# Rows turned by a transposing DMA, output rows added two steps behind the products

### Which function is being tuned?

```python
x = x + gnn(layernorm(x), adj)            # attention, elu
xt = layernorm(x).reshape(8192, 256)
logits = xt @ Wg + bg
top_vals, top_idx = top_k(logits, 2)
g = softmax(top_vals)                     # two gates for each token
for w1, w3, w2, gate in experts:          # W1, W3: 256 x 512, W2: 512 x 256
    y += gate * ((silu(xt @ w1) * (xt @ w3)) @ w2)
x = x + y
```

### Which lines change?

The rows of a tile are split into high and low parts as they were loaded, from SBUF, one step earlier than before; both parts (1024 float16 values in each of 128 partitions) go through one transposing DMA, issued by SyncE from SBUF to SBUF, ahead of the load of a later tile. The first two tiles are still turned on TensorE. The results of `down` lie in four PSUM banks instead of two, and `y_row` adds the rows of tile t - 2 in step t. A tile of 128 rows has one gather and one scatter instead of two.

```diff
-        xhi = [rows[0][:, i, 0:D].bitcast(F16).rearrange("p (k t) -> p k t", k=KD) for i in range(2)]
-        xlo = [rows[0][:, 2 + i, 0:D].bitcast(F16).rearrange("p (k t) -> p k t", k=KD) for i in range(2)]
+        WX = 2 * KD * TP
+        rows16 = rows[0][:].rearrange("p a b -> p (a b)").bitcast(F16)
+        turned = [rows16[:, i * WX:(i + 1) * WX] for i in range(2)]
+        split = [rows16[:, (2 + i) * WX:(3 + i) * WX] for i in range(2)]
+        xhi, xlo = ([b.rearrange("p (j m k t) -> p m k j t", j=2, m=2, k=KD)[:, m] for b in turned] for m in range(2))
+        xhi_rows, xlo_rows = ([b.rearrange("p (j m n) -> p m j n", j=2, m=2)[:, m] for b in split] for m in range(2))
+        xhi_cols, xlo_cols = ([b.rearrange("p (j m n) -> p m j n", j=2, m=2)[:, m] for b in turned] for m in range(2))
...
-        ps_a, ps_b, ps_y = banks[0:2], banks[2:4], banks[4:6]
+        ps_a, ps_b, ps_y = banks[0:2], banks[2:4], banks[4:8]
...
-                    sp.wait_ge(xt_done, t - 3)
+                    sp.wait_ge(xlo_ready, t - 3)
...
-            for t in range(OCT):
+            def turn_rows(t, s, n=2):
+
+                wait_apart(sp, xlo_ready, t + 1)
+                wait_apart(sp, b_done[1], t - 1)
+                to, rows_of = (b[s][:, 0:n * 2 * D].rearrange("p (b t) -> p b t", t=P) for b in (turned, split))
+                sp.dma_start(to, rows_of, transpose=True).then_inc(x_turned_by_dma[s], 16)
+
+            for t in range(5):
                 load_rows(t, t % 4, t < 4, halves(t))
+            for t in range(2, OCT):
+                turn_rows(t, t % 2, halves(t))
+                load_rows(t + 3, (t + 3) % 4, False, halves(t + 3))
             with sp.Fori(1, NSMALL) as o:
                 for k in range(OCT):
-                    load_rows(OCT * o + k, k % 4, size=halves(k))
-            with sp.Fori(MIXED // 4, NT // 4) as i:
-                for s in range(4):
-                    load_rows(4 * i + s, s)
-            for t in range(NT // 4 * 4, NT):
-                load_rows(t, t % 4)
+                    turn_rows(OCT * o + k, k % 2, halves(k))
+                    load_rows(OCT * o + k + 3, (k + 3) % 4, size=halves(k + 3))
+            with sp.Fori(MIXED // 4, (NT - 3) // 4) as i:
+                for k in range(4):
+                    turn_rows(4 * i + k, k % 2)
+                    load_rows(4 * i + k + 3, (k + 3) % 4)
...
-                for j in range(2):
+                for j in range(1 if is_small(t) else 2):
                     v.indirect_dma_start(xg[t % 2][:, j, :], None, out_rows,
                                          bass.IndirectOffsetOnAxis(ap=tokens_of(t)[:, j:j + 1], axis=0),
...
             def scatter(t):
-                for j in range(2):
+                for j in range(1 if is_small(t) else 2):
                     pool.wait_ge(yr_ready[j], t + 1)
                     if is_small(t):
                         pool.wait_ge(yr_ready[1], t + 1)
                     v.indirect_dma_start(out_rows, bass.IndirectOffsetOnAxis(ap=tokens_of(t)[:, j:j + 1], axis=0),
                                          yr[t % 2][:, j, :], None, bounds_check=T - 1,
-                                         oob_is_err=False).then_inc(y_stored[t % 2], 16)
+                                         oob_is_err=False).then_inc(y_stored[t % 2], 32 if is_small(t) else 16)
...
-            def x_high(t, s, first, n=2):
+            def x_high_rows(t, s, s4, i, turns, n=2):
+
+                act.wait_ge(xr_loaded[s4], 16 * (i + 1))
+                after(act, x_turned_by_dma[s], 16 * turns)
+                v.activation(xhi_rows[s][:, 0:n, :], xr[s4][:, 0:n, 0:D], ACT.Copy, scale=XS).then_inc(xhi_ready, 1)
+
+            def x_high(t, s):
                 act.wait_ge(xt_done, t + 1)
-                if not first:
-
-                    act.wait_ge(b_done[1], t - 1)
-                v.activation(xhi[s][:, :, 0:n * P], tokens(ps_xt[:], KD, n), ACT.Copy, scale=XS).then_inc(xhi_ready, 1)
+                v.activation(xhi_cols[s], ps_xt[:].rearrange("p (j n) -> p j n", j=2), ACT.Copy, scale=XS).then_inc(xhi_ready, 1)
...
-                    x_high(t + 2, s, False, n2)
+                    x_high_rows(t + 3, 1 - s, (k + 3) % 4, i + (k + 3) // 4, 2 * i + (k + 1) // 2, n3)
...
-            def x_low(t, s, n=2):
+            def x_low_rows(t, s, s4, n=2):
                 dve.wait_ge(xhi_ready, t + 1)
-                v.scalar_tensor_tensor(out=xlo[s][:, :, 0:n * P], in0=tokens(ps_xt[:], KD, n), scalar=XS,
-                                       in1=xhi[s][:, :, 0:n * P], op0=ALU.mult, op1=ALU.subtract).then_inc(xlo_ready, 1)
+                v.scalar_tensor_tensor(out=xlo_rows[s][:, 0:n, :], in0=xr[s4][:, 0:n, 0:D], scalar=XS,
+                                       in1=xhi_rows[s][:, 0:n, :], op0=ALU.mult, op1=ALU.subtract)\
+                    .then_inc(xlo_ready, 1)
...
-                    dve.wait_ge(yr_ready[0], t - 1)
-                    dve.wait_ge(yr_ready[1], t - 1)
+                    dve.wait_ge(yr_ready[0], t - 2)
+                    dve.wait_ge(yr_ready[1], t - 2)
...
-            def y_row(t, s, n, small=False):
-
+            def y_row(t, k, n, big, small=False):
+
+                s, y = k % 2, k % 4
                 dve.wait_ge(y_done, t + 1)
                 after(dve, y_stored[s], 32 * n)
                 dve.wait_ge(mchain, 4 * t + 4)
+                loaded = [32 * n + 16 * s + 16, 16 * big]
                 for j in range(2):
-                    dve.wait_ge(xg_loaded[j], 32 * n + 16 * s + 16)
+                    if small:
+                        dve.wait_ge(xg_loaded[0], loaded[0])
+                    else:
+                        dve.wait_ge(xg_loaded[j], loaded[j])
                     c, d = (0, slice(j * P, (j + 1) * P)) if small else (j, slice(0, D))
-                    v.scalar_tensor_tensor(out=yr[s][:, c, d], in0=ps_y[s][:, c * D:(c + 1) * D][:, d],
-                                           scalar=gate[s][:, c:c + 1], in1=xg[s][:, c, d], op0=ALU.mult,
+                    v.scalar_tensor_tensor(out=yr[s][:, c, d], in0=ps_y[y][:, c * D:(c + 1) * D][:, d],
+                                           scalar=gate[y][:, c:c + 1], in1=xg[s][:, c, d], op0=ALU.mult,
                                            op1=ALU.add).then_inc(yr_ready[j], 1)
...
-            def step(t, i, k, first=False, more=True, mixed=False, after_small=False):
+            LAG = 2
+
+            def big_tiles(t):
+
+                return t + 1 - min(NSMALL, (t + 1) // OCT)
+
+            def step(t, i, k, bigs, small=False, first=False, more=True, ahead=True, mixed=False):
 
 
                 s = k % 2
-                n1, n2 = (halves(k + 1), halves(k + 2)) if mixed else (2, 2)
-                if more:
-                    x_low(t + 2, s, n2)
-                if not (first and k == 0):
-                    y_row(t - 1, 1 - s, 2 * i + (k - 1) // 2, after_small or (mixed and halves(k - 1) == 1))
+                n1, n2, n3 = (halves(k + d) for d in (1, 2, 3)) if mixed else (2, 2, 2)
+                if ahead:
+                    x_low_rows(t + 3, 1 - s, (k + 3) % 4, n3)
+                if not (first and k < LAG):
+                    y_row(t - LAG, k - LAG, 2 * i + (k - LAG) // 2, bigs, small)
                 if more:
                     meta_copy(t + 2, s, (k + 2) % 4, i + (k + 2) // 4, n=n2)
                 hidden(t + 1, 0, False, n1)
-                slots(t + 1, 1 - s, (k + 1) % 4, first and k == 0, n1 == 1)
+                slots(t + 1, 1 - s, (k + 1) % 4, first and k < LAG, n1 == 1)
...
-            def up(t, s, w, first, n=2):
-                pe.wait_ge(xlo_ready, t + 1)
+            def up(t, s, w, first, n=2, turns=0):
+                if isinstance(turns, int) and turns == 0:
+                    pe.wait_ge(xlo_ready, t + 1)
+                else:
+                    pe.wait_ge(x_turned_by_dma[s], 16 * turns)
...
-            def down(t, s, w, first, n=2):
+            def down(t, s, y, w, first, n=2):
                 pe.wait_ge(hlo_ready[0], t + 1)
                 pe.wait_ge(hlo_ready[1], t + 1)
                 if not first:
-                    pe.wait_ge(yr_ready[0], t - 1)
-                    pe.wait_ge(yr_ready[1], t - 1)
+                    pe.wait_ge(yr_ready[0], t - 3)
+                    pe.wait_ge(yr_ready[1], t - 3)
...
-            def step(t, i, k, w, w_next, first=False, more=True, n=(2, 2, 2)):
+            def step(t, i, k, w, w_next, first=False, n=(2, 2)):
 
 
                 s = k % 2
-                if more:
-                    x_turn(t + 2, (k + 2) % 4, i + (k + 2) // 4, False, n[2])
-                up(t + 1, 1 - s, w_next, False, n[1])
+                up(t + 1, 1 - s, w_next, False, n[1], 2 * i + (k + 1) // 2)
                 if k == UNROLL - 1:
                     load_weights_at(i + 1)
-                down(t, s, w, first and k < 2, n[0])
+                down(t, s, k, w, first, n[0])
```

(107 more changed lines are left out.)

### What does the profiler show before the change?

How to read it: one execution, slowest core, us unless ns; L and a number is a source line. 1 busy time by engine, 2 the same in 40 slices (tenths; PEclk the granted TensorE clock), 3 DMA queues, 4 the chain that set the end, 5 groups by cost and what they waited for, 6 DMA issues and landing times.

```text
span 904.6 us, 23195 instructions
## 1 busy us (share of the span) xinstructions
PE 800.7 (89%) x6536; PEld 691.2 (76%) x6537; DVE 608.7 (67%) x1695; ACT 367.9 (41%) x744; POOL 506.3 (56%) x505
## 2 busy tenths in 40 slices
PE   6798778688885299999999999999999999899993
PEld 5576666566664198898898898989889898789992
DVE  5789988888888664566566565566465575476652
ACT  2566656656563042333343333333333343243330
POOL 4134777877876744555555455455455464464554
PEclk9898999799585599999999999999999999999997
DMA  6254476476363632323333233223233242233221
GB/s 164 66 161 154 153 232 210 123 215 219 104 202 113 229 115 83 107 75 98 103 94 96 80 86 97 78 84 102 70 105 91 59 117 84 65 112 100 76 68 56
DMA packets 76846, 105.02 MB, mean 116 GB/s; under 512 B 20206, under 2 KB 59246, under 8 KB 76786
## 3 DMA queue, kind: packets, MB, share of 16 engines
q1 hardware_dynamic: 56434, 52.63, 21.6%
q0 software_dynamic: 19776, 50.63, 16.5%
q10 hardware_dynamic: 576, 1.07, 0.3%
HBM read 61.50 MB, written 46.45 MB: 119 GB/s over the span
## 4 chain that ended last, share of the span: by engine, by line
PE 30%; DMA 28%; issue 16%; DVE 14%; POOL 5%; ACT 3%; POOLq 1%; SPq 1%; DVEq 1%; ACTq 0%
DMA xs<-out_dram,yidx 12%; DMA out_dram<-xs,yidx 6%; PE bank L1462 5%; PE bank L1463 5%; PE bank L1464 5%; DMA wst<-in_L_ffn_W_dram 4%; PE bank L1357 3%; POOL out_dram L651 2%; PE bank L1489 2%; PE bank L1490 2%; PE bank L1491 2%; DVE wmax L1034 2%; DVE xs L1249 2%; DVE wall L1050 2%; DMA xs<-out_dram,yidx_small 2%
## 5 line engine op out<-in xcount | busy, mean ns | idle before, releaser
L1462 PE MATMUL bank<-rows,wall 128*128 128x256 f16 (+1 forms) x1136 | 300.4, 268 | 7.1 <-DVE xs L1233 7.0
L1464 PE MATMUL bank<-rows,wall 128*128 128x256 f16 (+1 forms) x1136 | 300.2, 268 | 0.0
L1463 PE MATMUL bank<-rows,wall 128*128 128x256 f16 (+1 forms) x1136 | 300.1, 268 | 0.0
L788 ACT ACTIVATE exh<-xs 128x512 f16<-128x512 f32 (+1 forms) x142 | 86.4, 609 | 325.6 <-DVE xs L1233 325.6
L651 POOL DMA_INDIRECT out_dram<-xs,yidx x128 | 129.9, 1015 | 156.5 <-DVE xs L1249 133.8
L642 POOL DMA_INDIRECT xs<-out_dram,yidx x128 | 135.8, 1061 | 80.7 <-DMA out_dram<-xs,yidx 42.6
L589 POOL DMA_INDIRECT disp<-rows,idx x128 | 134.2, 1049 | 54.6 <-issue 54.3
L1249 DVE SCALAR_TENSOR_TENSOR xs<-bank,gate,xs 128x256 f32<-128x256 f32 (+1 forms) x142 | 65.9, 470 | 146.4 <-DMA xs<-out_dram,yidx 124.5
L1489 PE MATMUL bank<-wall,exh 128*128 x540 | 147.3, 273 | 1.7 <-DVE xs L1249 0.8
L1490 PE MATMUL bank<-wall,exh 128*128 x540 | 147.3, 273 | 0.0
L1491 PE MATMUL bank<-wall,uu 128*128 x540 | 147.2, 273 | 0.0
(11 more groups left out here) (206 smaller groups left out, 1157.9 us busy)
## 6 DMA issues: line engine op xcount, KB each, us to landing
wst<-in_L_ffn_W_dram SPq DMA_DIRECT2D x24, 512.0 KB
x1s<-disp SPq DMA_DIRECT2D x36, 260.0 KB, 3.0
xs<-in_x_dram SPq DMA_DIRECT2D x16, 512.0 KB, 5.4
out_dram<-x1s SPq DMA_DIRECT2D x16, 512.0 KB, 5.4
whs<-disp SPq DMA_DIRECT2D x28, 260.0 KB
adjs<-in_adj_dram SPq DMA_DIRECT2D x16, 128.0 KB, 5.7
disp<-rows,idx POOLq DMA_INDIRECT x128, 4.4
xs<-out_dram,yidx POOLq DMA_INDIRECT x128, 2.8
```

The lines of the kernel that those rows point to most:

```text
L1462: v.matmul(dst, hi, xh[:, k, :], start=(k == 0), stop=False)
L1463: v.matmul(dst, hi, xl[:, k, :], start=False, stop=False)
L1464: last = v.matmul(dst, lo, xh[:, k, :], start=False, stop=(k == KD - 1))
```

### How fast was the old version?

| | us |
|---|---|
| time before, median of 3 runs (901.97 to 905.4) | 902.35 |
| the profiled execution, its own time | 906.31 |
| its span in the profile | 904.6 |
| TensorE busy (matmuls) | 800.7, 89% of the span |
| VectorE busy | 608.7, 67% |
| GpSimd busy | 506.3, 56% |
| ScalarE busy | 367.9, 41% |
| TensorE busy from 400 to 800 us | 391.6 of 400 |
| granted TensorE clock from 400 to 800 us | 1.00 |
| the chain that ended last: PE, DMA, issue, DVE, POOL | 30%, 28%, 16%, 14%, 5% |

### What was predicted before the run?

The prediction took TensorE and the loop of gather, add and scatter to bound the expert stage together. From 902 us it took 19 (loop) and 7 (TensorE) and added 5 (DMA traffic): 881 us, range 858 to 922 us.

### What happened to the run time?

The edit cost 0.79% of the run time.

The changed kernel takes 910.17 us, the median of 20 runs, against 902.9 us for the kernel before in as many: a ratio of 1.0079 (95% interval 1.006 to 1.0097). It is slower by about 7 us. The profiled execution of the changed kernel took 912.92 us, and its span is 911.2 us, 6.6 us above the 904.6 us of before.

What follows compares the result with a forecast made beforehand.

Steps and rivals of the forecast that it cites:

- Two things bind the kernel together, TensorE and the loop: Expert stage: TensorE hardly waits (6.8 us in 400), and the loop of gather, add and scatter is just as tight.
- The relief is worth 26 us: Expert stage: 19 us gained in the loop and 7 us on TensorE, 26 us in all.
- 19 from the small tiles' gathers and scatters: Loop: one scatter and one gather fewer per small tile, 2.7 us in eight tiles, over seven such groups 19 us.
- 7 from TensorE at the end: Last 15 tiles, all large and mostly held by TensorE: 0.44 us each without the turn, 6.6 us.
- The turning DMA adds 5 us: DMA engines: 256 KB more per large tile, shared with gathers and scatters whose landing lies in the loop; taken as 5 us.
- the way to the other side: Loop: each gather landing 0.7 us later adds 50 us against 26 gained, about 926 us; chance of slower 0.28.
- Adding two steps behind lets TensorE run on and doesn't shorten the loop: Rows added two steps behind: TensorE runs on while the loop is late, the loop gets no shorter; no size given.
- TensorE seldom waits for a turn: TensorE's products: the turn by DMA has more than a step to land, so waits should be seldom; no size given.
- The range: Whole kernel: 858 to 922 us around 881 us; chances 0.62 faster, 0.10 the same, 0.28 slower.

### Why was the prediction wrong?

The main cause is the traffic of the transposing DMA in the loop of gather, add and scatter. With that DMA left out and all else kept the kernel took 887.5 us (0.9833 of before) instead of 910.2 us (1.0079); with a plain copy of the same bytes in its place it took 899.6 us (0.9968). The change as a whole adds up from the ratios in three steps: TensorE freed of its turns and one gather and scatter for each small tile gave -2.45%, 22 us (880.1 us, with no turn at all and the rows added one step behind); adding two steps behind cost +0.78%, 7 us; the DMA's turn cost +2.46%, 22 us. That these add up to the measured +0.79% is no test, as each step is the difference of two neighbouring runs. But the turn's cost does not hang on the order: with the rows added one step behind it is 1.0033 - 0.9755 = 2.8%, 25 us. And the traces, counted from the first product of the expert stage to the end of the span (591.2 us before), give nearly the same three steps: 23.3 us less, 5.0 us more and 23.4 us more. The longer lag is the least certain of the three, at some 4 to 7 us.

Point by point:

- **Two things bind the kernel together, TensorE and the loop.** Right. With one gather and scatter for a small tile as the only edit, the kernel before gained 0.7% (896.0 us), and TensorE then waited only 0.8 us in 400. With the gathers left out and the turns by DMA kept it took 863.2 us: without the loop TensorE sets the pace.
- **The relief is worth 26 us, 19 from the small tiles' gathers and scatters and 7 from TensorE at the end.** About right as a sum: 22 us, where neither the turn nor the longer lag took anything back. The loop then ran 48 tiles in 372.75 us (381.38 to 754.13 us) instead of 386.05 us, 2.2 us less for eight tiles, where 2.7 us was forecast. The share of 19 us for the small tiles was not to be had alone: with the second gather and scatter of each small tile left out as the only edit the kernel gained 6 us, as TensorE stood right behind the loop; that part needs TensorE's turns to go as well.
- **The turning DMA adds 5 us.** This is the step that failed, a mis-sized term: it was taken as 5 us without a row that gave it, and measured 22 us, 0.32 us for each tile of the loop over 48 tiles; the median gather landed 3.1 us after its issue with the turns and 2.9 us without them. The mechanism had been named, as the way to the other side, with 0.7 us a tile; half of that was enough, because the gain it eats is small.
- **Adding two steps behind lets TensorE run on and doesn't shorten the loop.** It was given no price, a term put at nothing, and it has one. The first addition comes a step later, so the loop, which sets the end, starts later: GpSimd's first scatter stood at 340.0 us instead of 331.8 us, 6.7 us later when counted from the stage's first product. Without the turn the lag of two steps cost 7 us by the medians against a lag of one (5.0 us in the traces: a start 8.0 us later, 3.0 us of it made good), with the turn 4 us. TensorE ended at 888.6 us, as before, and 22.6 us of loop were left behind it instead of 15.4 us.
- **TensorE seldom waits for a turn.** Right: with the turns kept and the gathers gone it waited 1.0 us in 400 for anything, and in the changed kernel at most 1.2 us of its waits ahead of the first products could be for a turn.
- **The range held the time, and the direction was wrong.** 881 us was forecast as the likeliest. With the relief of 22 us confirmed, the two terms that were taken as 5 us and as nothing, and came to 22 us and some 4 to 7 us, make the difference between a gain and a loss.

### What carries over to other kernels?

A loop that runs through DMA landings (gather, add, scatter, gather again) is a resource like an engine: moving work from a busy engine to the DMA queues charges it to that loop. Before such a move, compare what the engine saves (here 0.44 us a tile) with what the transfer adds to the loop (0.32 us a tile, from holding the DMA engines about 1.4 us), and count the engine's saving only as far as the loop lets it through. A software pipeline made one step deeper gives an engine slack, but where the loop it feeds sets the end, that loop's later start comes off the gain, less what the slack gives back (here a start 8.0 us later, of which 5.0 us reached the end).

### What did the runs show of the hardware?

A transposing DMA of two-byte values from SBUF to SBUF held the 16 DMA engines about twice as long as a plain copy of the same bytes: 97.5 / 69 = 1.41 us against 50.4 / 69 = 0.73 us for a transfer of mostly 256 KB, if all that the queue gained is put down to it, and it ran in 69,280 packets (some 250 bytes each) where the copy ran in 9,936. The Trainium skill, "Advanced Engine Details and Errata", section "X-Bar Transpose (TRN2)", says that "TRN2 transpose DMAs are as fast as regular DMAs"; the runs here differ, and by them the turn costs twice the copy, in engine time and in the kernel's time (22 us against 12 us).

SyncE's own row for one turn lasts 1.27 us where that of a load of 260 KB lasts 0.39 us and that of the plain copy 0.47 us. SyncE was not in the way: ScalarE, which waits for the loads and the turns that SyncE issues, stood idle 0.0 us for them from 400 to 800 us.
